# A fused cross-attention and expert-LoRA layer: the first block of tokens taken through the prologue as two halves

### What does this kernel compute?

```python
def xattn(q, ctx):                       # 16 heads of 8
    qh, kh, vh = q @ wq + bq, ctx @ wk + bk, ctx @ wv + bv        # per head
    scores = qh @ kh.T / sqrt(8)         # no softmax over the keys
    out = softmax(scores @ vh, axis=-1)  # softmax over the 8 numbers of a head
    return concat(out) @ wo.T + bo

def ffn(x):                              # 8 experts, rank 16, top 2, hidden 512
    t = x * rsqrt(mean(x * x) + 1e-6) * norm_w
    topw, topi = top_k(softmax(t @ gate_w.T), 2)      # topw divided by its sum
    h1 = t @ w1.T + 2.0 * (t @ a1[e].T) @ b1[e].T     # for each expert e
    h3 = t @ w3.T + 2.0 * (t @ a3[e].T) @ b3[e].T
    act = silu(h1) * h3
    out_e = act @ w2.T + 2.0 * (act @ a2[e].T) @ b2[e].T
    return sum over the two experts of topw * out_e

x = x + xattn(LN(x), ctx)
x = x + ffn(LN(x))
```

### What does the change do?

- Block 0 is processed as two halves of two tiles in every step of the prologue, and each half has PSUM banks of its own (`pair_a`, `pair_b`). Its signals count two per step.
- The first loads of `x` and of the context are split in two, `wkv` is loaded first on ScalarE's queue, and all of `a13`, `b1`, `b3` is issued ahead of ScalarE's first computation.
- The low parts of the weights are made on GpSimd. Their raw copies share memory with `act_second` and `v_parts`. Those of `w2a2` and `b2` are made inside the loop of block 0.
- The norm weight is multiplied into the turned tokens (`tok_turned`, `tok_low`); the LoRA scale 2 goes into the spread masks. `gate`, `a13`, `w13`, `b13` and `b2` are taken as loaded.
- Normalising `x` of block 1 moves from VectorE to ScalarE; the moments of block 2 move ahead of the products `umf` of block 0.
- The base part (`w13`) of the first two hidden products is issued before the loop, ahead of the LoRA part; `turn_heads(1)` comes after the second hidden product and not after the first.
- In the loop the maximum of the attention output (`top_of_o`) and the gap of the logits (`top_gap`) are calls of their own, at the same places.

In the cut diff, the helpers that are left out take a half `i` as a further argument (`cols(i)`, `span(i)`, `groups(i)`, `upto(i)` give its columns, tiles, groups and signal count).

```diff
--- before.py
+++ after.py
@@ -141,10 +164,13 @@
...
+
+w13_raw, b13_raw = act_second[:, 0:2, :], act_second[:, 2:4, :]
...
 v_parts = sb("v_parts", [P, 2, BLK])
+w2a2_raw = v_parts[:].rearrange("p k (c d) -> p (k c) d", d=D + ER)
...
@@ -156,23 +182,50 @@
...
+pair_a, pair_b = (even_ps, odd_ps), (z_ps, b_ps)
+
+def xn_t_bank(n, i):
+    return pair_a[i] if n == 0 else h1_ps[0] if n < AHEAD else z_ps
...
+def heads_bank(n, i):
+    return pair_a[i] if n == 0 else even_ps
...
+def u_bank(n, s):
+    return (odd_ps, even_ps)[s] if n == 0 else h3_ps[s]
...
-    sp.dma_start(wkv_sb[:], wkv).then_inc(qkv_w_in, 16)
+    for i in HALVES:
+        sp.dma_start(flat(x_in[0])[:, cols(i)], x[:, cols(i)]).then_inc(x_first[i], 16)
...
+    def first_masks(i):
+        pe.wait_ge(logits_done.sem, logits_done.of(0, upto(i)))
...
+            for j, t in enumerate(tiles(i)):
+                mm = nc.tensor.matmul(pair_b[i][:, (2 * k + j) * P:(2 * k + j + 1) * P],
+                                      spread[:, k, t].rearrange("p e r -> p (e r)"), ident_bf[:],
+                                      start=True, stop=True)
...
+    def hidden_base(b, n, s):
+        c = STEPS[n][0]
...
     def hidden(b, n, halves=(0, 1)):
...
-                                      stop=(i == 2), skip_group_check=True)
-            mm.then_inc(done.sem, 1)
+            if b > 0 or n >= 2:
+                hidden_bank_free(b, n, s)
+                if STEPS[n][1] == 0:
+                    hidden_base(b, n, s)
...
+    pe.wait_ge(wkv_in, 16)
+    keys_values_ahead(0, 0)
+    keys_values_ahead(0, 1)
+    pe.wait_ge(ident_in, 16)
+    turn_x(0, 0)
+    turn_x(0, 1)
+    keys_times_values(0, 0)
+    keys_times_values(0, 1)
     pe.wait_ge(qkv_w_in, QKV_W_IN)
-    keys_values_ahead(0, 0)
-    pe.wait_ge(ident_in, 16)
-    turn_x(0)
-    keys_values_ahead(0, 1)
-    queries(0)
-    keys_times_values(0)
-    attention_out(0)
+    queries(0, 0)
+    queries(0, 1)
+    attention_out(0, 0)
+    attention_out(0, 1)
     keys_values_ahead(1, 0)
+    keys_values_ahead(1, 1)
     turn_x(1)
-    keys_values_ahead(1, 1)
+    turn_heads(0, 0)
+    turn_heads(0, 1)
+    pe.wait_ge(wo_ready, 1)
+    project(0, 0)
+    project(0, 1)
     queries(1)
-    turn_heads(0)
-    pe.wait_ge(wo_ready, 1)
-    project(0)
     keys_times_values(1)
+    turn_tok(0, 0)
+    turn_tok(0, 1)
+    pe.wait_ge(lora_w_in, LORA_W_IN)
+    gate(0, 0)
+    gate(0, 1)
     attention_out(1)
-    turn_tok(0)
-    pe.wait_ge(gate_w_ready, 1)
-    gate(0)
-    pe.wait_ge(w_lo_ready, 1)
+    pe.wait_ge(w_lo_ready, 2)
     lora_in(0, 0)
     lora_in(0, 1)
     pe.wait_ge(ident_bf_ready, 1)
-    spread_masks(0)
+    first_masks(0)
+    first_masks(1)
+    pe.wait_ge(w_lo_ready, 3)
+    for s in range(2):
+        hidden_bank_free(0, 0, s)
+        hidden_base(0, 0, s)
     turn_ratio(0)
-    pe.wait_ge(w_lo_ready, 3)
+    for s in range(2):
+        hidden_bank_free(0, 1, s)
+        hidden_base(0, 1, s)
+    pe.wait_ge(w_lo_ready, 4)
     for b in range(BLOCKS):
         late, early = b + 1 < BLOCKS, b + 2 < BLOCKS
         hidden(b, 0)
-        if late:
+        if late and b > 0:
             turn_heads(b + 1)
         hidden(b, 1)
...
+    def tok_turned(n, i=WHOLE):
+        sc.wait_ge(tok_t_mm.sem, tok_t_mm.of(n, upto(i)))
+        src = tok_bank(n, i)[:, cols(i)]
+        nc.scalar.activation(tok_t[:, cols(i)], src, ACT.Identity, scale=nw_sb[:, 0:1]).then_inc(tok_t_done.sem, 1)
+        nc.scalar.activation(t_split[n % 2][0][:, cols(i)], src, ACT.Identity, scale=nw_sb[:, 0:1])\
+            .then_inc(t_hi_done.sem, 1)
...
-    sc.dma_start(ctx_in[:], ctx_t[:, 0:BLK]).then_inc(ctx_loaded.sem, 16)
+    sc.dma_start(wkv_sb[:], wkv).then_inc(wkv_in, 16)
+    for i in HALVES:
+        sc.dma_start(ctx_in[:, cols(i)], ctx_t[:, cols(i)]).then_inc(ctx_first[i], 16)
     sc.dma_start(bkv_sb[:], wkv_b.partition_broadcast(P)).then_inc(qkv_w_in, 16)
     sc.dma_start(bq_sb[:], wq_b).then_inc(qkv_w_in, 16)
     sc.dma_start(bo_sb[:], wo_b.partition_broadcast(P)).then_inc(attn_w_in, 16)
     sc.dma_start(nw_raw[:], norm_w).then_inc(lora_w_in, 16)
-    sc.dma_start(gate_raw[:], gate_t).then_inc(lora_w_in, 16)
-    sc.dma_start(a13_raw[:, 0, :], a1_t).then_inc(lora_w_in, 16)
...
+    for s, w in enumerate((a1_t, a3_t)):
+        sc.dma_start(a13_raw[:, s, :], w).then_inc(lora_w_in, 16)
+    for s, w in enumerate((b1, b3)):
...
+    nc.scalar.copy(wkv_split[0][:], wkv_sb[:]).then_inc(w_hi_ready, 1)
+    x_turned(0, 0)
+    x_turned(0, 1)
     sc.wait_ge(qkv_w_in, QKV_W_IN)
-    queries(0)
-    sc.dma_start(a13_raw[:, 1, :], a3_t).then_inc(lora_w_in, 16)
-    sc.dma_start(iota_sb[:], expert_iota.partition_broadcast(P)).then_inc(lora_w_in, 16)
-    sc.dma_start(b13_raw[:, 0, :], b1).then_inc(hidden_w_in, 16)
-    sc.dma_start(b13_raw[:, 1, :], b3).then_inc(hidden_w_in, 16)
-    exp_o(0)
+    queries(0, 0)
+    queries(0, 1)
+    sc.wait_ge(lora_w_in, LORA_W_IN)
+    nc.scalar.copy(a13[0][:], a13_raw[:]).then_inc(w_hi_ready, 1)
+    exp_o(0, 0)
+    exp_o(0, 1)
+    normal_x(1)
+    sc.wait_ge(hidden_w_in, HIDDEN_W_IN)
+    nc.scalar.copy(w13[0][:], w13_raw).then_inc(w_hi_ready, 1)
+    heads_turned(0, 0)
+    heads_turned(0, 1)
     x_turned(1)
+    nc.scalar.copy(b13[0][:], b13_raw).then_inc(w_hi_ready, 1)
     queries(1)
-    heads_turned(0)
     sc.wait_ge(nw_ready, 1)
-    sc.wait_ge(lora_w_in, LORA_W_IN)
-    nc.scalar.activation(a13[0][:], a13_raw[:], ACT.Identity, scale=nw_sb[:, 0:1]).then_inc(w_hi_ready, 1)
-    sc.wait_ge(hidden_w_in, HIDDEN_W_IN)
-    nc.scalar.activation(w13[0][:], w13_raw[:], ACT.Identity, scale=nw_sb[:, 0:1]).then_inc(w_hi_ready, 1)
-    nc.scalar.activation(b13[0][:], b13_raw[:], ACT.Identity, scale=LORA_SCALE).then_inc(w_hi_ready, 1)
-    tok_turned(0)
+    tok_turned(0, 0)
+    tok_turned(0, 1)
+    spread_onehot(0, 0, 0)
+    spread_onehot(0, 1, 0)
+    spread_onehot(0, 0, 1)
+    spread_onehot(0, 1, 1)
+    first_masks(0)
+    first_masks(1)
+    exp_gap(0)
+    first_um_high(0, 0)
+    first_um_high(0, 1)
     exp_o(1)
+    ratio_turned(0)
+    first_um_high(1, 0)
+    first_um_high(1, 1)
     sc.wait_ge(down_w_in, DOWN_W_IN)
-    nc.scalar.copy(w2a2[0][:], w2a2_raw[:]).then_inc(w_hi_ready, 1)
-    spread_onehot(0, 0)
-    spread_onehot(0, 1)
-    exp_gap(0)
-    nc.scalar.activation(b2_split[0][:], b2_raw[:], ACT.Identity, scale=LORA_SCALE).then_inc(w_hi_ready, 1)
-    mask(0, 0)
-    mask(0, 1)
-    nc.scalar.copy(wkv_split[0][:], wkv_sb[:]).then_inc(w_hi_ready, 1)
-    um_high(0, 0)
-    ratio_turned(0)
-    um_high(0, 1)
+    nc.scalar.copy(w2a2[0][:], w2a2_raw).then_inc(w_hi_ready, 1)
+    nc.scalar.copy(b2_split[0][:], b2_raw[:]).then_inc(w_hi_ready, 1)
     ctx_high(2)
     for b in range(BLOCKS):
...
+    def tok_low(n, i=WHOLE):
...
+        nc.vector.scalar_tensor_tensor(out=t_split[n % 2][1][:, cols(i)], in0=tok_bank(n, i)[:, cols(i)],
+                                       scalar=nw_sb[:, 0:1], in1=as_f32(t_split[n % 2][0][:, cols(i)]),
+                                       op0=ALU.mult, op1=ALU.subtract).then_inc(t_lo_done.sem, 1)
...
+    def first_mask_u(k, i):
+        ve.wait_ge(masks_done.sem, masks_done.of(0, i + 1))
+        ve.wait_ge(u_mm.sem, u_mm.of(0))
+        for s in range(2):
+            nc.vector.tensor_tensor(umf[k][:, s, cols(i)], u_bank(0, s)[:, cols(i)], masks[0][:, k, cols(i)],
+                                    ALU.mult).then_inc(umf_done.sem, 1)
...
-    def low(i, split, raw, scale):
-        ve.wait_ge(w_hi_ready, i + 1)
...
-    moments_x(0)
+    moments_x(0, 0)
+    moments_x(0, 1)
     ve.wait_ge(ident_in, 16)
     nc.vector.tensor_copy(ident_bf[:], ident[:]).then_inc(ident_bf_ready, 1)
-    normalise(xn, x_in[0], mv, rstd, rstd_done, 0, xn_done)
+    first_normalise(xn, x_in[0], mv, rstd, rstd_done, xn_done, 0)
+    first_normalise(xn, x_in[0], mv, rstd, rstd_done, xn_done, 1)
     ve.wait_ge(qkv_w_in, QKV_W_IN)
     keys_values(0, 0)
-    moments_x(1)
     keys_values(0, 1)
     ve.wait_ge(attn_w_in, ATTN_W_IN)
-    mask_ktv(0)
     nc.vector.scalar_tensor_tensor(out=wo_sb[:], in0=bo_sb[:], scalar=1.0 / HEADS, in1=wo_raw[:],
                                    op0=ALU.mult, op1=ALU.add).then_inc(wo_ready, 1)
-    ve.wait_ge(xn_t_mm.sem, xn_t_mm.of(0))
-    normalise(xn, x_in[1], mv, rstd, rstd_done, 1, xn_done)
-    shift_o(0)
+    moments_x(1)
+    mask_ktv(0, 0)
+    mask_ktv(0, 1)
+    for i in HALVES:
+        top_of_o(0, i)
+        shift_o(0, i)
     ve.wait_ge(lora_w_in, LORA_W_IN)
     nc.vector.tensor_scalar(nw_sb[:], nw_raw[:], (1.0 + RMS_EPS) ** -0.5, None, ALU.mult).then_inc(nw_ready, 1)
-    sum_exp(0)
+    sum_exp(0, 0)
+    sum_exp(0, 1)
     keys_values(1, 0)
     keys_values(1, 1)
+    for i in HALVES:
+        residual(0, i)
+        moments_x1(0, i)
+    mask_ktv(1)
+    first_normalise(tok, x1[0], mv2, rstd2, rstd2_done, tok_done, 0)
+    first_normalise(tok, x1[0], mv2, rstd2, rstd2_done, tok_done, 1)
```

(182 more changed lines are left out.)

372 lines of the change are left out of this document (181 added, 191 removed).

### What does the profiler show before the change?

The page is one execution under the profiler, slowest core; times in us unless marked ns, Lnnn a source line. Parts: engine busy times, 40 slices in busy tenths (PEclk is TensorE's granted clock), DMA queues, the critical chain, the costliest instruction groups (busy, mean ns, idle before and its releaser), DMA issues. The chain is left out here.

```text
span 324.2 us, 4571 instructions
## 1 busy us (share of the span) xinstructions
PE 298.4 (92%) x1535; PEld 241.4 (74%) x1535; DVE 225.4 (70%) x612; ACT 194.2 (60%) x322; POOL 181.7 (56%) x164
## 2 busy tenths in 40 slices
PE   1865689999999999999999999999999999998994
PEld 1644467888888878878787888888787878786873
DVE  2768757797568956696668956696658945972475
ACT  1153666477674786587664776487655757663431
POOL 2111079925795278816795288717781289417920
PEclk9999599999999999999999999999999999999998
DMA  6521002000200002000100011000000000000000
GB/s 187 166 71 64 2 1 65 2 0 1 68 32 0 2 10 88 2 0 3 65 32 3 0 30 70 0 0 2 1 32 2 1 0 32 2 1 3 32 0 32
DMA packets 7271, 8.95 MB, mean 28 GB/s; under 512 B 1232, under 2 KB 3792, under 8 KB 7248
## 3 DMA queue, kind: packets, MB, share of 16 engines
q1 hardware_dynamic: 5664, 7.54, 7.1%
q10 hardware_dynamic: 1584, 1.12, 1.3%
HBM read 6.56 MB, written 2.10 MB: 27 GB/s over the span
## 5 line engine op out<-in xcount | busy, mean ns | idle before, releaser
L738 ACT ACTIVATE silu<-h_ps 128x512 f32<-128x512 f32 x64 | 38.2, 596 | 37.9 <-PE h_ps L507 37.0
L974 DVE TENSOR_TENSOR act_first<-silu,h_ps 128x512 f32<-128x512 f32 x32 | 22.0, 687 | 44.3 <-ACT silu L738 24.4
L507 PE MATMUL h_ps<-um_hi,b_hi 128*128 128x512 f32 x128 | 51.4, 402 | 0.1
L507 PE MATMUL h_ps<-um_hi,b_lo 128*128 128x512 f32 x128 | 50.9, 398 | 0.0
L507 PE MATMUL h_ps<-um_lo,b_hi 128*128 128x512 f32 x128 | 50.8, 397 | 0.0
L1178 POOL TENSOR_TENSOR heads<-e_o,rec_o 128x512 f32<-128x512 f32 x8 | 14.6, 1827 | 61.0 <-DVE rec_o L904 61.0
L1206 POOL TENSOR_TENSOR scaled<-act_second,ratio 128x512 f32<-128x512 f32 x24 | 30.9, 1291 | 21.0 <-DVE act_second L974 20.7
L497 PE MATMUL h_ps<-t_hi,w_hi 128*128 128x512 f32 x64 | 28.7, 448 | 1.9 <-ACT ratio L730 1.9
L1184 POOL TENSOR_TENSOR um_lo<-umf,um_hi 128x1024 fp32r<-128x1024 f32 x8 | 19.1, 2391 | 18.6 <-ACT um_hi L734 18.6
L974 DVE TENSOR_TENSOR act_second<-silu,h_ps 128x512 f32<-128x512 f32 x32 | 21.4, 684 | 10.8 <-PE h_ps L507 10.8
L507 PEld LDWEIGHTS h_ps<-um_lo,b_hi 128*128 128x128 f32 x128 | 24.2, 189 | 5.8
(11 more groups left out here) (196 smaller groups left out, 781.4 us busy)
## 6 DMA issues: line engine op xcount, KB each, us to landing
x_in<-in_x_dram SPq DMA_DIRECT2D x8, 256.0 KB, 3.0
ctx_in<-in_ctx_t_dram SPq DMA_DIRECT2D x7, 256.0 KB, 3.2
out_dram<-y SPq DMA_DIRECT2D x7, 256.0 KB, 2.0
w_raw<-in_w_t_dram SPq DMA_DIRECT2D x2, 256.0 KB, 6.2
b_raw<-in_b_dram ACTq DMA_DIRECT2D x2, 256.0 KB, 4.9
ctx_in<-in_ctx_t_dram ACTq DMA_DIRECT2D x1, 256.0 KB, 3.8
w2a_raw<-in_w_t_dram SPq DMA_DIRECT2D x1, 256.0 KB, 3.6
w2a_raw<-in_a_t_dram SPq DMA_DIRECT2D x1, 256.0 KB, 4.2
```

Source lines behind the costliest of these rows:

```text
L507: mm = nc.tensor.matmul(banks[n % 2][:], b13[w][:, s, cols], um[k][m][:, s, :], start=False, stop=(i == 2), skip_group_check=True)
L738: nc.scalar.activation(silu[:, n % SILU_RING, :], h1_ps[n % 2][:], ACT.Silu).then_inc(silu_done.sem, 1)
L974: nc.vector.tensor_tensor((act_first, act_second)[k][:, c, :], silu[:, n % SILU_RING, :], h3_ps[n % 2][:], ALU.mult).then_inc(act_done.sem, 1)
```

### What were the times without the change?

| | value |
|---|---|
| median of 3 runs | 326.31 us |
| the profiled execution's own time | 325.95 us |
| its span | 324.2 us |
| TensorE matmul, busy | 298.4 us, 92% |
| VectorE (DVE), busy | 225.4 us, 70% |
| ScalarE (ACT), busy | 194.2 us, 60% |
| GpSimd (POOL), busy | 181.7 us, 56% |
| first matmul starts | 6.88 us |
| attention output of block 0, first residual, starts on VectorE | 22.53 us |
| first hidden product (line 497) starts | 37.64 us |
| third hidden product (line 507) starts | 48.86 us |
| TensorE busy in 0 to 37.6 us | 20.10 us |
| TensorE busy in 37.6 to 45 us | 7.14 us |

### What was predicted before the run?

TensorE was taken to bound all work from 90 us on (busy 35.89 of 36 us). 2.46 + 2.7, about 5.1 us, less 0.5 us for the clock, left 4.6 us: 321.7 us predicted, range 319.3 to 324.3.

### What happened to the run time?

Faster: a run takes 1.7% less time than it did.

| | before | after |
|---|---|---|
| median, us | 326.29 (4 runs, 326.27 to 327.21) | 321.29 (4 runs, 319.77 to 321.91) |
| ratio to before, with its 95% interval | | 0.9831 [0.9805, 0.9856] |
| the profiled execution's own time, us | 325.95 | 320.82 |
| its span, us | 324.2 | 319.0 |
| TensorE matmul, busy us | 298.4 | 298.6 |

The change takes 5.0 us off, 1.5%. TensorE does the same amount of work; the time came out of the waits at the front. The runs of the changed kernel lie up to 2.1 us apart, those of before 0.9 us, so differences of half a microsecond between kernels of this kind are not read here.

The account below looks back on a forecast made before the run.

Parts of the forecast that it names:

- Place and bound: The change acts on the first 50 us; TensorE binds from 90 us on, so prologue savings survive almost whole.
- the last hold-up: Before TensorE stays full: the turning of block 2's x at 48.15 us, not the first hidden product.
- the prediction's sum: At the front: 2.46 us of ScalarE's idle time plus 2.7 us from its earlier arrival, about 5.1 us.
- 0.5 us was foreseen for the clock: TensorE still waits for block 1's heads, so a low-clock stretch can reach the full part; 0.5 us taken off.
- The idle 2.46 us of ScalarE: ScalarE's wait for the shift before normalising block 2's x; early moments and moved splits gain all 2.46 us.
- ScalarE 2.7 us earlier by the halves: In the prologue, halves move the mask products some 2.7 us earlier from 34.65 us, and ScalarE follows by the same.
- the estimate for the mask products: One-hot difference about 4 us earlier than 32.65 us; moments of about 1.3 us now ahead, so products move 2.7 us.
- The base products of the first two hidden products: Issued early on TensorE, they fill idle time and are not counted again.
- The splits taken off VectorE: Masks and weight splits delayed block 2's moments to 43.35 us; removing the splits counts within the 2.46 us.

### Why was the prediction right, and where its terms were not?

The main cause of the 5.0 us is that the two halves of block 0 overlap from engine to engine through the prologue. With block 0 taken whole again and all else as changed, the kernel took 329.67 us against 321.29 us: 8.4 us. With block 0 whole, the rest of the change together cost 3.35 us against the kernel before, and 2.2 us of that is one long normalisation of the tokens, which waits for GpSimd's low part of `b13`: block 0 whole and without it took 327.44 us. In halves and without it the kernel took 319.88 us, so without the long normalisation the halves are worth 7.6 us.

- Place and bound. The prediction said that the later work is bound by TensorE and keeps what the front saves, and that the last hold-up is the turning of block 2's x. This held: the turning came 6.35 us earlier (41.80 us, from 48.15 us) where the prediction's sum made it 5.1 us, and 5.2 us of them were left at the end of the span. Of what was given back, 0.5 us was foreseen for the clock. The half clock did last 1.2 us beyond the turning, an estimated 0.6 us of work. The waits for other engines were missing: up to 90 us TensorE now waited 0.6 us for GpSimd's `v_lo` and 0.2 us for VectorE's `z_lo`, neither of which it did before. They come without the clock too: with the low part of `b13` made behind the tokens, the clock was 1.00 from the turning on (40.99 us), and still 277.4 us passed to the end, against 276.05 us before. GpSimd now makes the low part of `w2a2` in the first block (2.39 us at 46.29 us), but that alone does not make `v_lo` late: with block 0 whole it did so too (2.40 us at 54.19 us), and TensorE did not wait for `v_lo` there. What else it takes stays open.
- The idle 2.46 us of ScalarE, counted whole. The mechanism was right, the size not: with the moments put back to the end the wait came back as 1.74 us, and the kernel took 1.5 us more. VectorE no longer makes the weight splits ahead of them, so even the late moments came 4.8 us earlier than before (38.58 us, from 43.35 us), while ScalarE reached its wait 4.0 us earlier (39.95 us, from 43.99 us).
- ScalarE 2.7 us earlier by the halves. The mask products moved 3.6 us, and ScalarE was free for block 2's x 4.2 us earlier (its normalisation started 6.7 us earlier, 2.46 us of them the wait). The step that failed is in the estimate for the mask products: it put the one-hot difference 4 us earlier (measured 4.5 us) and then took 1.3 us off for the moments that now stand ahead of them, but those cost the mask products nothing, since with the moments elsewhere the products started at the same time (31.12 and 31.05 us): they waited for the masks.
- The base products of the first two hidden products, issued early, were taken to fill idle time and were not counted. This step was wrong. With them back in the loop the kernel took 1.3 us more, because TensorE then came to block 1's heads 1.75 us later, and ScalarE's next steps hang on those heads.
- The splits taken off VectorE. The prediction had them in VectorE's way to the moments of block 2 and counted their removal as part of the 2.46 us. With those of `w13` and `b13` back on VectorE the kernel took 321.37 us, the same. What they cost on GpSimd was not in the sum at all: the split of `b13` ran beside the normalisation of the tokens, stretched one of its four steps from 0.34 to 2.28 us, and with one wait that kept it clear the kernel took 319.88 us. With the two splits on VectorE no step was stretched (345 ns at most), but the first mask product started 1.0 us later, at 32.07 us.

So the predicted 321.7 us stood 0.4 us from the measured time, with the right place and the right main mechanism, but by terms that offset each other: the wait counted 1.0 us too high, the base products 1.3 us too low, the gain from the halves too low, and the GpSimd stall and part of the later waits missing. The parts do not simply add: the value of the halves was measured in the new order; a kernel of before with the halves alone was not tried, nor were the split loads, the norm weight on the tokens and block 1's normalisation on ScalarE each by itself.

### What carries over to other kernels?

When a prologue is one chain through all engines, cutting its first block into two halves with PSUM banks of their own can be worth more than the shorter steps say, in part because it also keeps TensorE busy and its clock up; look in the windows for the stretches that run at 0.50. Before moving float32 element-wise work to GpSimd, list what VectorE does at the same moment: a single instruction whose largest duration is far over its median is the sign, and one wait can be the cure. Products that can be made before a wait should be, even when they seem to fill idle time only, if something that others wait for stands behind them in the same queue.

### What did the runs show of the hardware?

- A VectorE `TENSOR_SCALAR` of 128 x 128 float32 from SBUF to SBUF took 2,282 ns instead of 338 ns while a GpSimd `TENSOR_TENSOR` of 128 x 1024 ran from 21.11 to 23.45 us; with the GpSimd instruction placed behind, all four took 337 to 346 ns. The Trainium skill, "SBUF — State Buffer", section "SBUF: two separate sides", says that VectorE in a two-port mode and GpSimd share a port pair under an exclusive lock that the first one keeps for its whole instruction. The trace agrees for this pair: the stretched normalisation ends at 23.53 us, 0.08 us behind GpSimd's instruction, and with block 0 whole the first one ended at 27.90 us, 0.08 us behind it. It does not agree for a small GpSimd instruction: beside the power of two numbers a row (20.44 to 21.21 us) two of the normalisations ran in 337 and 340 ns.
- The same stretching shows at other steps of the changed kernel, in both directions. A `TENSOR_SCALAR` of 128 x 4 on VectorE took 1.03 us beside GpSimd's `heads` (36.44 to 38.36 us), and 0.16 us in the kernel before, where it ran clear of it. GpSimd's `shift` of 128 x 4 took 0.73 us beside VectorE's `um_lo`, and 0.20 us with the split of `b13` placed behind, where it ran clear of it. What these two cost the kernel was not tried.
- The granted clock fell to 0.50 (1.2 GHz) after TensorE had been nearly idle: it was busy 0.41 us between 20 and 22.5 us in the changed kernel, and 0.31 us between 16 and 18 us with block 0 whole, where the clock was down at 19.5 us and the eight float32 products of the projection then took 2.05 us instead of 1.13 us. The Trainium skill, "TensorE: Matmul & The Clock Gate", section "What's actually happening", says that the gate follows how busy the array has been of late. That agrees with these rows. In the changed kernel the low stretch moved to 22.5 to 29.4 us, where the masks wait behind TensorE, and returned from 39.6 to 43 us.
- A halved step costs more than half of a whole one: a `TENSOR_TENSOR` of 128 x 256 from PSUM on VectorE took 0.41 us and one of 128 x 512 took 0.69 us; the power on GpSimd took 0.70 and 0.77 us for two numbers of a row and 1.01 us for four.
